# A wider buffer for the memset ahead of each gather in a graph network kernel

## The chip, the cores and the metric

The kernel runs on one core of a Trainium2 chip. The metric is the device time of one execution in microseconds; before the change it is 2177.88 us, the median of three runs (2177.86 to 2180.51).

## The reference, cut to what matters

Two layers run over 3125 nodes with 256 features and 50000 edges sorted by target node. Each layer adds a graph aggregation and a mixer (or attention) to the nodes, and then a mixture of experts. The change touches only the aggregation of the two layers:

```python
# layer 0
agg_h = jax.ops.segment_sum(feat_n[src], dst, num_segments=N)
agg_e = jax.ops.segment_sum(edge_feat, dst, num_segments=N)
in_deg = jax.ops.segment_sum(ones, dst, num_segments=N)
# layer 1
messages = edge_val[:, None] * embeddings[edge_src]
neighbor_emb = jax.ops.segment_sum(messages, edge_dst, num_segments=embeddings.shape[0])
```

## The kernel before

The node rows lie in a table in HBM (`table0`, `table1`). Edges are worked in tiles of 128, one edge on each partition. The first 72 tiles are counted in another way (class `Head`). The other 319 tiles of each layer are worked by class `EdgeSums` in 54 groups (`EG`, numbered from 0), six tiles in a group and one in the last. Per group:

- POOL gathers the source rows of each tile with one indirect DMA (`gather`, L656), 128 rows of 1 KB. Ahead of each gather it writes zeros into a buffer that nobody reads (`rest`, L654), and waits on the semaphore `paused` that this memset raises. So there are 319 memsets and 319 gathers in a layer, 638 of each in all.
- VectorE makes the marks that say which edge belongs to which node (`mark`), TensorE multiplies marks and gathered rows (`products`, L715) and adds the group before with a shift (L719), ScalarE copies the sums out (`move`, L727), and SyncE stores them (`store`).
- The gathered rows lie in a ring of four slots (`RING + 1`). The gather of group g first waits until the products of group g - 4 are done (semaphore `used`, raised at the end of L719).

This work isn't a stage of its own. It is dealt out beside dense work, in six stages that follow one another, each a block whose end is a barrier of all engines: in layer 0 the edge list (group 0 is gathered there), the channels (`qkv_channels`, gathers of groups 1 to 17, products of 0 to 14) and the mixer (`mixer`, gathers 18 to 53, products 15 to 53); in layer 1 the keys (`keys_and_values`, gathers 0 to 5, products 0 to 3), the attention (`attend`, gathers 6 to 22, products 4 to 20) and the feed-forward (`feed_forward`, gathers 23 to 53, products 21 to 53). POOL has hardly anything else to do in these stages. TensorE takes its dense matmuls and the products of the groups in a fixed order, so that whatever stands behind a group's products waits with them. Between layer 0's mixer and layer 1's keys, and after the feed-forward, come stages without this work.

Of the kernel before, what the change touches and what calls it, by code (L numbers as in the profile page):

```python
# [14 lines left out]
P = 128  # L15
# [56 lines left out]
class Chain:  # L72


    def __init__(self, eng, sem, base=0):
        self.eng, self.sem, self.base, self.n = eng, sem, base, 0
# [528 lines left out]
class EdgeSums:  # L605
# [5 lines left out]
    def __init__(self, nc, ctx, tag, edges, table, sums, cleared, width, weighted, edge_rows=None, onehot=None, ring=RING):  # L611
        m = Memory(nc, ctx, tag)
        self.ring = ring
        self.edges, self.table, self.sums, self.cleared = edges, table, sums, cleared
        self.width, self.weighted, self.edge_rows = width, weighted, edge_rows
        self.message = m.sb("message", [P, self.ring * GE * width])
        self.onehot = m.sb("onehot", [P, self.ring * GE * W]) if onehot is None else onehot
        self.shift = m.sb("shift", [P, self.ring * P])
        self.span = m.sb("span", [P, 2 * width])
        self.rest = m.sb("rest", [P, 1])  # L620
        self.partial = m.ps("partial", [P, 512])
        self.paused = m.sem("paused")
        self.gathered, self.featured = ([m.sem(f"{n}{k}") for k in range(ring)] for n in ("gathered", "featured"))
        self.counting, self.marked, self.shifted, self.used, self.moved, self.stored = (
            m.sem(n) for n in ("counting", "marked", "shifted", "used", "moved", "stored"))
# [2777 lines left out]
```

## Time and profile before

| | |
|---|---|
| time, median of 3 runs | 2177.88 us |
| the profiled execution: time, span | 2177.88 us, 2175.8 us |
| busy: TensorE, VectorE, POOL, ScalarE | 1802.7, 1249.2, 984.2, 708.5 us |
| gathers (L656): count, busy, mean | 638, 624.4 us, 979 ns |
| memsets ahead of them (L654): count, busy, mean | 638, 75.6 us, 119 ns |
| granted clock of TensorE, mean | 0.915 |

In the rows below, times are in us unless marked ns, and PE is TensorE, DVE VectorE, ACT ScalarE. A group row of the page reads: line, engine, operation, out<-in, xcount | busy us, mean ns of one | idle time of the engine just before them, and what ended it. In a timeline row the bracket holds the idle time before the instruction and what released it; "issue" is a release that the profile doesn't show, and "PEq L111" or "POOLq L111" is the engine's own sequencer, at the barrier between two stages. In a windows row stand the stretch, its length, and for PE, PEld (weight loads), DVE, ACT and POOL the busy us with the count of instructions, then the clock granted to TensorE (1.00 is full), the busy share of the DMA engines and GB/s. Each fp32 matmul has two records, so six tiles show as x12.

### The profile page before, as it was taken

The numbers are of one execution on the slowest core, as the hardware profiler recorded it, in microseconds if no ns is written. First come the engines' busy times: TensorE is split into PE (matmuls) and PEld (weight loads), VectorE is DVE, ScalarE is ACT, GpSimd is POOL, SyncE is SP. The second block draws the span as 40 slices with busy tenths as digits, with TensorE's granted clock in tenths as the row PEclk, the third lists the DMA queues.
The fourth block names the chain that finished last, engine by engine and source line by source line (L and its number), as shares of the span: only waits on it lengthen the run. The fifth ranks groups of instructions, "written<-read, shape, count | busy, mean of one in ns | idle before, by whom it ended". The sixth has DMA issues, their size and how long they took to land. (4 is left out here: it accounts for less than half of the span.)

```text
span 2175.8 us, 35585 instructions
## 1 busy us (share of the span) xinstructions
PE 1802.7 (83%) x10583; PEld 1413.6 (65%) x10584; DVE 1249.2 (57%) x3264; ACT 708.5 (33%) x1624; POOL 984.2 (45%) x1571
## 2 busy tenths in 40 slices
PE   7499689876485999999975999869999764999976
PEld 5266466554354999999962556546776642888865
DVE  6654796985565454444458657734454575333336
ACT  4222334443530121212127941123322231233324
POOL 0576786785111222222220547878877000455542
PEclk9999899988696999999986899979999886999998
DMA  7565554554641101011114324444444227122234
GB/s 237 153 155 139 151 143 122 148 139 109 252 182 46 37 29 37 30 36 33 33 48 138 97 61 158 114 124 112 137 123 122 86 90 320 56 65 63 65 80 133
DMA packets 171241, 239.50 MB, mean 110 GB/s; under 512 B 74145, under 2 KB 139261, under 8 KB 168692
## 3 DMA queue, kind: packets, MB, share of 16 engines
q0 software_dynamic: 42336, 112.74, 18.4%
q1 hardware_dynamic: 116884, 113.45, 16.1%
q10 hardware_dynamic: 11904, 11.96, 1.7%
q8 instruction: 47, 0.77, 0.1%
q14 instruction: 70, 0.57, 0.1%
HBM read 184.86 MB, written 56.12 MB: 111 GB/s over the span
## 5 line engine op out<-in xcount | busy, mean ns | idle before, releaser
L656 POOL DMA_INDIRECT agg_message<-table,edges_src x638 | 624.4, 979 | 177.7 <-POOL agg_rest L654 172.2
L2825 PEld LDWEIGHTS ex_p_h<-ex_xT,ex_own_up 128*128 128x128 f32 (+1 forms) x2464 | 281.3, 192 | 2.7 <-issue 1.4
L2825 PE MATMUL ex_p_h<-ex_xT,ex_own_up 128*128 128x128 f32 (+1 forms) x2464 | 282.0, 276 | 1.0 <-DVE ex_xT L2876 1.0
L2784 POOL DMA_INDIRECT ex_x<-moe_in,route_token_at x58 | 57.3, 987 | 311.8 <-PE ex_p_x L2815 242.3
L2880 DVE COPY ex_own_up<-moe_up 128x1280 f32 x114 | 100.5, 882 | 168.7 <-PE ex_p_h L2825 167.9
L654 POOL MEMSET agg_rest<- 128x1 f32 x638 | 75.6, 119 | 185.0 <-DMA table<-layer_XN 74.9
L715 PE MATMUL agg_partial<-agg_message,moe_up 128*64 128x321 f32 x638 | 113.7, 495 | 44.2 <-issue 22.0
L2950 POOL DMA_INDIRECT ex_x<-moe_in,route_token_at x66 | 64.3, 975 | 174.1 <-PE ex_p_x L2981 93.8
L2868 ACT ACTIVATE ex_gate_h<-ex_p_h 128x640 f32<-128x640 f32 x56 | 39.4, 704 | 315.3 <-PE ex_p_h L2825 315.3
L3021 ACT COPY ex_own_up<-moe_up 128x1024 f32 x66 | 68.9, 1046 | 209.9 <-PE ex_p_h L2994 169.4
L2994 PEld LDWEIGHTS ex_p_h<-ex_xT,ex_own_up 128*128 128x128 f32 x1024 | 119.3, 195 | 16.2 <-issue 14.9
L2994 PE MATMUL ex_p_h<-ex_xT,ex_own_up 128*128 128x128 f32 x1024 | 124.3, 281 | 4.7 <-issue 1.1
L3045 DVE TENSOR_SCALAR ex_hT<-ex_p_h,ex_up_b 128x128 f32<-128x128 f32 x256 | 72.1, 344 | 90.8 <-PE ex_p_h L2994 90.8
L3003 PE MATMUL ex_p_y<-moe_down,ex_hT 128*128 x512 | 115.8, 379 | 0.0
L727 ACT COPY agg_span<-agg_partial 128x321 f32<-128x321 f32 (+1 forms) x108 | 43.0, 398 | 216.4 <-PE agg_partial L719 201.2
L715 PEld LDWEIGHTS agg_partial<-agg_message,moe_up 128*64 128x64 f32 x638 | 47.6, 151 | 87.8 <-issue 60.0
L3003 PEld LDWEIGHTS ex_p_y<-moe_down,ex_hT 128*128 128x128 f32 x512 | 94.8, 190 | 11.5
L715 PE MATMUL agg_partial<-agg_message,agg_onehot 128*64 128x256 f32 x638 | 86.3, 407 | 19.1 <-PEq L111 8.7
L2793 POOL DMA_INDIRECT moe_out<-ex_y,route_row_at x56 | 56.6, 1012 | 81.8 <-DVE ex_y L2885 77.6
L2174 PE MATMUL ff_p_h<-ff_xT,layer_w 128*128 128x320 f32 x320 | 92.1, 441 | 0.5 <-ACT ff_xT L2105 0.5
L2189 PE MATMUL ff_p_y<-layer_w,ff_hT 128*128 128x256 f32 x400 | 90.2, 379 | 0.9 <-ACT ff_hT L2123 0.9
L719 PE MATMUL agg_partial<-agg_span,agg_shift 128*128 128x321 f32 (+2 forms) x212 | 85.6, 487 | 0.0
(666 smaller groups left out, 3708.3 us busy)
## 6 DMA issues: line engine op xcount, KB each, us to landing
moe_up<-in_f_w SPq DMA_DIRECT2D x8, 1386.0 KB, 20.1
agg_message<-in_edge_rows SPq DMA_DIRECT2D x54, 192.0 KB, 3.9
agg_message<-table,edges_src POOLq DMA_INDIRECT x638
sums<-agg_span SPq DMA_DIRECT2D x107, 80.2 KB
moe_up<-in_f_w SPq DMA_DIRECT2D x4, 2048.0 KB, 14.7
moe_down<-in_f_w SPq DMA_DIRECT2D x4, 2048.0 KB, 31.5
sums<-agg_span SPq DMA_DIRECT2D x107, 64.0 KB
moe0b_down<-in_f_w SPq DMA_DIRECT2D x8, 768.0 KB, 9.3
```

Source lines behind the costliest of these rows:

```text
L654: pool.memset(self.rest[:, :], 0.0).then_inc(self.paused, 1)
L656: pool.indirect_dma_start(out=to[:, k * w:k * w + D], out_offset=None, in_=self.table, in_offset=bass.IndirectOffsetOnAxis(ap=self.edges.s ...
L715: mm = pe.matmul(self.partial[h * W:(h + 1) * W, 0:w], hot[:, k * W:(k + 1) * W], msg[:, k * w:(k + 1) * w], start=(k % RUN == 0), stop=(g ...
L719: mm = pe.matmul(self.partial[to, 0:w], self.slot_shift(g)[:, to], self.held(g - 1), start=False, stop=True)
L2174: mm = pe.matmul(p_h[q % 2][:, s * 512:s * 512 + GH], w1_[:, c * FF + q * P:c * FF + (q + 1) * P], xT[:, c * GN + s * GH:c * GN + (s + 1) ...
L2189: mm = pe.matmul(p_y[n % 2][:, 0:D], hT[:, q * GN + n * P:q * GN + (n + 1) * P], w2_[:, q * D:(q + 1) * D], start=(q == 0), stop=(q == M - 1))
L2825: return pe.matmul(to, own_up[:, o:o + n], xT[:, k * D + c * P:k * D + (c + 1) * P], start=(c == 0), stop=(c == 1))
L2880: dve.tensor_copy(own_up[:, a:b], at(up, e * U0 + a, b - a)).then_inc(up_copied, 1)
L2994: mm = pe.matmul(p_h[k][:, q * P:(q + 1) * P], own_up[k][:, c * H1 + q * P:c * H1 + (q + 1) * P], xT[:, k * D + c * P:k * D + (c + 1) * P] ...
L3003: mm = pe.matmul(p_y[k][:, 0:D], hT[k][:, q * P:(q + 1) * P], at(down, ex[k] * (HQ * D) + q * D, D), start=(q == 0), stop=(q == HQ - 1))
L3021: act.copy(own_up[k][:, :], at(up, expert(act, r, k) * (2 * H1), 2 * H1)).then_inc(up_copied, 1)
L3045: ins = dve.tensor_scalar(hT[k][:, q * P:(q + 1) * P], p_h[k][:, q * P:(q + 1) * P], at(up_b, ex[k] * HQ + q, 1), 0.0, ALU.add, ALU.max)
```

## The change

The buffer that each memset fills becomes 128 elements wide on each partition instead of one, so the memset writes 512 bytes on each partition instead of 4. Number, order and waits of the instructions stay as they are, and nobody reads the buffer.

```diff
         self.span = m.sb("span", [P, 2 * width])
-        self.rest = m.sb("rest", [P, 1])
+        self.rest = m.sb("rest", [P, P])
         self.partial = m.ps("partial", [P, 512])
```

The buffer grows by 508 bytes on each partition; the tensors that the stages of layer 0 allocate behind it lie 480 bytes further on.

On POOL, this is the start of the stream of gathers in layer 0 (`edgelist_widths` is the last small table of the edge list, `agg_rest` the buffer, `agg_message` the ring):

```order
 L288 AFFINE_SELECT edgelist_first<-const_ones 128x128
 L291 MEMSET edgelist_widths 128x1 x12
-L654 MEMSET agg_rest 128x1
-L656 DMA agg_message<-table,edges_src 128x256
-L654 MEMSET agg_rest 128x1
-L656 DMA agg_message<-table,edges_src 128x256
```

```order
+L654 MEMSET agg_rest 128x128
+L656 DMA agg_message<-table,edges_src 128x256
+L654 MEMSET agg_rest 128x128
+L656 DMA agg_message<-table,edges_src 128x256
+L654 MEMSET agg_rest 128x128
```

Only the shape of each memset differs; nothing stands at another place, and the other engines' instructions are the same.

## Rows read from the trace of the kernel before

**Rows 1.** The page, section 5: the gathers and the memsets ahead of them (columns as explained above)
```profile
L656 POOL DMA_INDIRECT agg_message<-table,edges_src x638 | 624.4, 979 | 177.7 <-POOL agg_rest L654 172.2
...
L654 POOL MEMSET agg_rest<- 128x1 f32 x638 | 75.6, 119 | 185.0 <-DMA table<-layer_XN 74.9
```

**Rows 2.** POOL in order of time: start us, us, engine, line, operation [idle before, releaser]
```profile
1428.12 0.11 POOL L654 MEMSET agg_rest<- 128x1 f32 x1
1428.50 0.96 POOL L656 DMA_INDIRECT agg_message<-table,edges_src  x1 [0.27 <-POOL agg_rest L654]
1429.46 0.11 POOL L654 MEMSET agg_rest<- 128x1 f32 x1
```

**Rows 3.** POOL's groups by line and shape: xcount | busy us, mean ns | idle before
```profile
L154 POOL MEMSET const_before<- 128x128 f32 x1 | 0.2, 201 | 0.0
...
L3397 POOL MEMSET const-float32-1.0<- 128x1 f32 x1 | 0.1, 104 | 0.0
```

**Rows 4.** Line 654: duration ns min/median/max; idle before it (us, times) until
```profile
L654 POOL MEMSET agg_rest<- x638: 98/113/478, 67.3 to 1680.5; 128x1 f32 x160
...
  PE agg_partial L719: 26.2, 11
```

**Rows 5.** Order of time, end of the channels stage: POOL, VectorE, TensorE
```profile
211.36 0.10 POOL L654 MEMSET agg_rest<- 128x1 f32 x1 [1.84 <-PE agg_partial L719]
...
225.03 3.92 POOL L656 DMA_INDIRECT agg_message<-table,edges_src  x1 [0.27 <-POOL agg_rest L654]
...
229.33 0.94 POOL L656 DMA_INDIRECT agg_message<-table,edges_src  x1 [0.27 <-DVEq L111]
...
224.64 3.48 DVE L995 TENSOR_TENSOR layer_XN<-layer_XN,mapping_share 128x3200 f32<-128x3200 f32 x1
...
231.40 2.94 PE L715 MATMUL agg_partial<-agg_message,moe_up 128*64 128x321 f32 x10 [6.46 <-PEq L111]
```

**Rows 6.** Mixer: POOL, then TensorE in order of time; engines' busy time in the stretch
```profile
339.71 0.10 POOL L654 MEMSET agg_rest<- 128x1 f32 x1 [8.93 <-PE agg_partial L719]
...
528.68 0.94 POOL L656 DMA_INDIRECT agg_message<-table,edges_src  x1 [1.63 <-issue]
...
531.52 3.48 PE L715 MATMUL agg_partial<-agg_message,moe_up 128*64 128x321 f32 x12 [3.13 <-issue]
...
339.70:531.00 191.30, 149.74 (x872) 103.38 (x870) 164.34 (x320) 90.67 (x226) 150.78 (x278) 0.92 0.55 143
```

**Rows 7.** Attention stage, POOL and then TensorE in order of time
```profile
1326.33 0.10 POOL L654 MEMSET agg_rest<- 128x1 f32 x1 [0.75 <-PE agg_partial L719]
...
1415.11 0.94 POOL L656 DMA_INDIRECT agg_message<-table,edges_src  x1 [0.27 <-POOL agg_rest L654]
...
1431.17 0.94 POOL L656 DMA_INDIRECT agg_message<-table,edges_src  x1 [0.27 <-POOLq L1791]
...
1417.86 1.49 PE L715 MATMUL agg_partial<-agg_message,agg_onehot 128*64 128x256 f32 x6 [2.42 <-DMA agg_message<-table,edges_src]
...
1432.89 1.55 PE L715 MATMUL agg_partial<-agg_message,agg_onehot 128*64 128x256 f32 x6 [8.67 <-PEq L111]
```

**Rows 8.** Feed-forward: POOL, TensorE in order of time; engines' busy time in the stretch
```profile
1663.16 0.94 POOL L656 DMA_INDIRECT agg_message<-table,edges_src  x1 [0.27 <-POOL agg_rest L654]
...
1666.00 1.51 PE L715 MATMUL agg_partial<-agg_message,agg_onehot 128*64 128x256 f32 x12 [1.47 <-issue]
...
1675.92 1.52 PE L715 MATMUL agg_partial<-agg_message,agg_onehot 128*64 128x256 f32 x12 [1.02 <-issue]
...
1432.50:1681.90 249.40, 240.31 (x1159) 169.37 (x1160) 117.29 (x363) 74.86 (x147) 198.40 (x362) 0.97 0.44 126
```

**Rows 9.** POOL in order of time: memsets that were stretched, and what followed one
```profile
236.69 0.48 POOL L654 MEMSET agg_rest<- 128x1 f32 x1
...
1416.06 0.21 POOL L654 MEMSET agg_rest<- 128x1 f32 x1
1416.54 0.94 POOL L656 DMA_INDIRECT agg_message<-table,edges_src  x1 [0.27 <-POOL agg_rest L654]
```

## The prediction, made before the changed kernel had run

> **What bounds the kernel now.** I read the page's groups first. The gather is POOL's largest work: 638 indirect DMAs of 979 ns mean, each behind a small memset of 119 ns mean [rows 1]. The question is whether POOL's pace sets the time anywhere, so the next view is POOL in order of time. Two steps of the stream show the cycle [rows 2]: the memset takes 0.11 us, 0.27 us pass until its semaphore lets the DMA instruction go, that takes 0.96 us (0.94 for most), and the next memset starts at its end. From memset to memset it is 1.34 us, and nothing in it overlaps.
>
> Does POOL wait for anybody? A group's first memset waits for the ring buffer (its slot, used four groups earlier). Over 108 groups the trace has 11 such waits on L719, 26.2 us together [rows 4]. So POOL mostly runs freely, and a longer cycle adds up from one wait to the next. Who waits for POOL? I looked in TensorE's timeline at the stage ends.
>
> Mixer, layer 0: POOL's last ring wait ends at 339.71 (group 30). The last gather of group 52 ends at 529.62 and TensorE starts its products at 531.52, after 3.13 us idle [rows 6]. Is that wait for the gather? The row says only "issue". In the attention stage the same sight is labelled: last gather of a group ends at 1416.05, TensorE starts at 1417.86, released by the gather's DMA [rows 7]. So 1.8 to 1.9 us from a gather's end to the products is what a bare transfer and start take, and group 52 with 1.90 has no slack. The mixer's end hangs on the gather stream.
>
> Attention, layer 1: POOL's last ring wait ends at 1326.33, and its last gather of the stage at 1432.11. TensorE starts the next stage at 1432.89, after 8.67 us at the stage's barrier [rows 7]. POOL arrives last there.
>
> Feed-forward, layer 1: group 50's last gather ends at 1664.10, TensorE starts at 1666.00 after 1.47 us idle [rows 8]: 1.90 again, no slack.
>
> Channels, layer 0: the last gather before the barrier ends at 230.27, TensorE goes on at 231.40 after 6.46 us [rows 5]. POOL is last there too, after a ring wait at 211.36 which absorbs what came before.
>
> **The change part by part.** It adds one thing, 127 more elements per partition in each of 638 memsets. It moves nothing in any queue and adds no wait. The wait that exists (the gather on the memset) has the rest of the stream behind it.
>
> Price of one. The trace has 128x128 f32 memsets on POOL: 201 ns, beside 104 ns for 128x1 [rows 3]. The loop's own memset has a median of 113 ns [rows 4]. From 113 to 201 is 88 ns, from 104 to 201 is 97. I take 0.09 us, since the loop's own value is the nearer row. Upper bound: 201 - 98 (the shortest, rows 4) = 0.103 us. Lower bound: nothing, if the DMA instruction shortens by what the pause grows. Against that stands a memset that was stretched to 0.21 us: the DMA behind it started 0.27 us after its end and took 0.94 us as always [rows 9]. A longer pause was paid in full there, so I stay near the upper end.
>
> Where it counts, from ring wait (which starts afresh relative to TensorE) to the point where TensorE has no slack:
> - Channels, two groups of 6 from 211.36: 12 x 0.09 = 1.1 us. The ring wait there is 1.84 us, and several earlier ones (they are among the 26.2 us of rows 4) take up what groups 1 to 15 add; what could be left over is under 1 us.
> - Mixer, groups 30 to 52, 23 x 6 = 138 gathers: 12.4 us. Between the barrier and group 30 are 12 groups, 72 x 0.09 = 6.5 us, and the ring wait of 8.93 us [rows 6] hides them. Behind group 52 ScalarE and VectorE finish the stage one after the other, with no second path that is later.
> - Attention, groups 10 to 22, 13 x 6 = 78 gathers: 7.0 us at the barrier.
> - Feed-forward, groups 23 to 50, 28 x 6 = 168 gathers: 15.1 us. POOL starts this stage at the barrier, level with TensorE. The last groups don't add to it: group 51 starts 9.9 us after group 50 on TensorE, and POOL needs only 8.8 us for six gathers (249.4 / 181 x 6 = 8.3, plus 0.54) [rows 8], so TensorE is the later one again. At 1675.92 TensorE was idle 1.02 us for something else [rows 8]; it may swallow 1.0.
>
> Costed at nothing: group 0 of layer 0, where VectorE still works on the edge list behind POOL's end, and the six groups of the keys stage, whose products lie far behind their gathers. Uncovered they would be 6 x 0.09 = 0.5 us and 36 x 0.09 = 3.2 us.
>
> Sum: 1.1 + 12.4 + 7.0 + 15.1 = 35.6 us. The profiled execution took 2177.88 us (span 2175.8), the same as the median of the runs. Forecast 2177.9 + 35.6 = 2213.5 us. With 0.103 us for each of the 396 gathers it is 40.8 (2218.7); with 0.088 and less the 1.0 it is 33.8 (2211.7).
>
> Ports. One memset of this loop took 478 ns against the usual 113, beside VectorE's 128x640 work, and one DMA instruction 3.92 us against 0.94, beside a VectorE instruction of 3.48 us [rows 5, 9]. If such hits grew with the memset's size, the mean excess of 21 ns (119 - 98) would double: 0.02 x 396 = 8 us more, 2221.
> The Trainium skill, SBUF — State Buffer, section "SBUF: two separate sides", says that the pair of ports which VectorE and GpSimd share is locked exclusively for a whole instruction, and the loser blocks until it ends. By that rule the stall is what is left of VectorE's instruction, whatever the memset's size, and the sum stays 35.6; the 3.92 us agree with a lock (3.48 and the usual work), and I leave the 8 us to the range. The same rule lets a longer memset hold VectorE off. VectorE is busy 164 of 191 us in the mixer [rows 6]; 138 x 0.09 = 12 us more would still fit into the 27 us idle.
>
> **The rivals.**
> A. TensorE's clock adds to it. Granted clock and idle time go together: 0.92 with 149.7 of 191.3 us busy in the mixer, 0.97 with 240.3 of 249.4 in the feed-forward [rows 6, 8]. The feed-forward would come near 9 in 10 busy. Where TensorE waits for the gather, slower matmuls fill idle time and cost nothing. They cost behind the last bound group: groups 50 and 51 and at least one more of their kind, 9.9 us each, are some 29 us, and a quarter of it at half the clock would add 7 us. Behind group 52 of the mixer the clock was mixed already. Time: 2213.5 + 7 = 2220.5.
> B. Part of the memset is hidden. The hop of 0.27 us from its recorded end to the DMA may run partly beside it; if half the growth is covered, it is 396 x 0.045 = 18 us: 2196. Against it: the hop is 0.27 us behind a memset of 0.11 and behind one of 0.21 [rows 2, 9].
> C. No change: the gather instructions hold a fixed cadence and absorb the pause, 2178. It asks that [rows 9] be chance.
> D. Faster: the pause is there to let the DMA side rest, and a longer one removes all waiting in the DMA instruction. Its mean is 979 ns, its usual value 0.94 us; if growth is absorbed and 0.039 us goes away in each of the 396 that count, it is 15 us less: 2163. It decides if the DMA instruction falls by more than 0.09 us. Nothing seen falls below 0.94, so only 0.04 is there to be had, under half of what the memset costs.
>
> **How the numbers follow.** Forecast (2210 to 2217) 0.70; A 0.15; B 0.09; C 0.04; D 0.02. The range of 8 in 10 takes in the forecast, most of A and the upper part of B: 2205 to 2223. About 0.2% (4.4 us) is what a measurement of this kernel can tell from no change; slower by more than that: 0.70 + 0.15 + 0.09 = 0.94; same 0.04; faster 0.02.
>
> **What would show it.** Right: L654's mean at about 0.21 us, L656 still 979 ns and the hop 0.27; L656 from memset to memset 1.42; the stages longer by 1, 12, 7 and 15 us, all other stages by nothing. Wrong: a shorter DMA instruction (C, D), TensorE at lower clock with a later end than POOL's (A), ring waits that stay as they are with no stage longer (C). It would also be wrong if TensorE's waits at 531.52 and 1666.00 were not for the gather.

## The result, and the profile after

The changed kernel takes 2227.11 us (median of 4, 2226.04 to 2228.98), the kernel before 2178.41 us beside it. The ratio is 1.0231 with a 95% interval of 1.0219 to 1.0244: 48.7 us slower, where I had forecast 35.6 us and a range up to 2223. The direction came as forecast, and so did the places where the gathers hold TensorE up; the size did not. The profiled execution took 2229.18 us with a span of 2227.1, that is 51.3 us more span than the one before.

The groups of the page that answer to [rows 1]:

```profile
L656 POOL DMA_INDIRECT agg_message<-table,edges_src x638 | 633.7, 993 | 177.6 <-POOL agg_rest L654 172.1
...
L654 POOL MEMSET agg_rest<- 128x128 f32 x638 | 143.7, 225 | 164.3 <-DMA table<-layer_XN 74.9
```

The two lines by themselves, durations in ns as minimum/median/maximum:

```profile
L654 POOL MEMSET agg_rest<- x638: 205/219/542, 67.6 to 1734.2; 128x128 f32 x160
...
L656 POOL DMA_INDIRECT agg_message<-table,edges_src x638: 952/954/4146, 68.1 to 1734.7; - x160
```

The memset's mean went from 119 to 225 ns and the gather instruction's from 979 to 993. In order of time the cycle of [rows 2] is now this (columns as there):

```profile
1448.95 0.22 POOL L654 MEMSET agg_rest<- 128x128 f32 x1
1449.44 0.95 POOL L656 DMA_INDIRECT agg_message<-table,edges_src  x1 [0.27 <-POOL agg_rest L654]
1450.40 0.22 POOL L654 MEMSET agg_rest<- 128x128 f32 x1
```

0.22 us of memset, 0.27 us until the DMA instruction goes, 0.95 us for it: 1.445 us from memset to memset (median), where it was 1.329. That is 0.116 us more in each gather; I had put in 0.09.

The four points of [rows 5 to 8] after the change, POOL and TensorE in order of time:

```profile
235.20 0.95 POOL L656 DMA_INDIRECT agg_message<-table,edges_src  x1 [0.27 <-DVEq L111]
...
237.27 1.34 PE L715 MATMUL agg_partial<-agg_message,moe_up 128*64 128x321 f32 x4 [12.37 <-PEq L111]
...
345.91 0.20 POOL L654 MEMSET agg_rest<- 128x128 f32 x1 [2.10 <-PE agg_partial L719]
...
551.24 0.95 POOL L656 DMA_INDIRECT agg_message<-table,edges_src  x1 [1.63 <-issue]
...
554.07 3.19 PE L715 MATMUL agg_partial<-agg_message,moe_up 128*64 128x321 f32 x12 [4.09 <-issue]
...
1462.63 0.95 POOL L656 DMA_INDIRECT agg_message<-table,edges_src  x1 [0.27 <-DVEq L111]
...
1464.36 1.12 PE L715 MATMUL agg_partial<-agg_message,agg_onehot 128*64 128x256 f32 x4 [9.70 <-PEq L111]
...
1715.33 1.48 POOL L656 DMA_INDIRECT agg_message<-table,edges_src  x1 [0.27 <-POOL agg_rest L654]
...
1718.72 2.83 PE L715 MATMUL agg_partial<-agg_message,agg_onehot 128*64 128x256 f32 x12 [2.83 <-issue]
...
1729.99 1.30 PE L715 MATMUL agg_partial<-agg_message,agg_onehot 128*64 128x256 f32 x10 [0.94 <-issue]
```

In this order: the end of the channels (POOL done at 236.15, TensorE on at 237.27, the barrier); the mixer's ring wait at group 30, still there but 2.10 us instead of 8.93; the mixer's group 52 (POOL done at 552.19, products at 554.07); the attention's barrier (POOL done at 1463.58, TensorE on at 1464.36); the feed-forward's group 50 (1716.81, products at 1718.72) and group 51. The lag from a group's last gather to its products is 1.88 and 1.91 us at groups 52 and 50, as before. So TensorE waits for the gathers at the same places, only later.

How much later each stage ends, from TensorE's rows here and in [rows 5 to 8]:

| stage | forecast | measured | from |
|---|---|---|---|
| channels | 1.1 | 5.9 | 237.27 - 231.40 |
| mixer, to group 52 | 12.4 | 16.7 | 554.07 - 531.52 = 22.55, less 5.9 |
| given back from there to layer 1 | 0 | -2.0 | shift of 20.57 at the keys' first products |
| attention | 7.0 | 10.9 | 1464.36 - 1432.89 = 31.47, less 20.57 |
| feed-forward, to group 50 | 15.1 | 21.3 | 1718.72 - 1666.00 = 52.72, less 31.47 |
| group 50 to 51 | 0 | 1.3 | 1729.99 - 1675.92 = 54.07 |
| given back after it | 0 | -2.8 | span 51.3 |

### The profile page after: what moved, and what is told of

Its sections match the earlier page's. It is cut to its first block and busy times, and to the rows that moved or that the text cites. A ratio compares the mean times of both kernels' runs of the same rounds, so it can differ in the third digit from the quotient of the medians.

```text
span 2227.1 us, 35585 instructions
## 1 busy us (share of the span) xinstructions
PE 1809.3 (81%) x10583; PEld 1416.7 (64%) x10584; DVE 1251.1 (56%) x3264; ACT 709.0 (32%) x1624; POOL 1062.2 (48%) x1571
## 5 line engine op out<-in xcount | busy, mean ns | idle before, releaser
L656 POOL DMA_INDIRECT agg_message<-table,edges_src x638 | 633.7, 993 | 177.6 <-POOL agg_rest L654 172.1
L654 POOL MEMSET agg_rest<- 128x128 f32 x638 | 143.7, 225 | 164.3 <-DMA table<-layer_XN 74.9
L715 PEld LDWEIGHTS agg_partial<-agg_message,agg_onehot 128*64 128x64 f32 x638 | 47.0, 147 | 79.8 <-issue 62.3
```

The source lines that it names most:

```text
L654: pool.memset(self.rest[:, :], 0.0).then_inc(self.paused, 1)
L656: pool.indirect_dma_start(out=to[:, k * w:k * w + D], out_offset=None, in_=self.table, in_offset=bass.IndirectOffsetOnAxis(ap=self.edges.s ...
L715: mm = pe.matmul(self.partial[h * W:(h + 1) * W, 0:w], hot[:, k * W:(k + 1) * W], msg[:, k * w:(k + 1) * w], start=(k % RUN == 0), stop=(g ...
```

## The experiments

**The place alone.** The buffer stays 128 wide, the memset writes one element of it. This tells the memset's cost from that of moved tensors.

```diff
+        self.rest = m.sb("rest", [P, P])
+            pool.memset(self.rest[:, 0:1], 0.0).then_inc(self.paused, 1)
```

> The buffer is 128 wide as in the change, the memset writes one element per partition as before. Theory 1 (all of the 48.7 us is POOL's longer cycle): 2178.4 us within 2, memset 113 ns, gather instruction 944 ns, cycle 1.329 us. Theory 2 (part comes from where the tensors lie): the gather instruction stays at the 954 ns of the changed kernel, cycle 1.339 us, and the time is 2182 us or more.

Measured: 2179.21 us against 2179.68 beside it, ratio 0.9995 (0.9985 to 1.0005), memset 113 ns and gather instruction 944 ns in the median. Theory 1 holds; where the tensors lie costs nothing that can be told from 0.15%.

**Four other widths, and the kernel before beside one of them.** Each of these kernels ran once.

```diff
-            pool.memset(self.rest[:, :], 0.0).then_inc(self.paused, 1)
+            pool.memset(self.rest[:, 0:P // 2], 0.0).then_inc(self.paused, 1)    # 64 wide; also 0:8 and 0:2
...
-        self.rest = m.sb("rest", [P, P])
+        self.rest = m.sb("rest", [P, 2 * P])    # 256 wide, with the memset of the change
```

> Memset 64 wide. Linear in the width: memset 166 ns (113 + 63 x 0.835), cycle 1.39 us. The channels' ring waits (8.1 us) hide 102 x 0.06 = 6.1 us, mixer 138 x 0.06 = 8.3, attention 4.7, feed-forward 10, together 23 us: about 2201 us. If the 10 ns of the gather instruction are a step that any wider memset takes, it is at 954 ns here too; if they grow with the width, at 949.

> Memset 256 wide. Linear: memset 326 ns, cycle 1.55 us, 0.223 us more for each gather. Now the ring waits ahead of the mixer's group 30 are used up as well: channels 102 x 0.223 - 8.1 = 14.7, mixer 210 x 0.223 - 9.0 = 37.9, attention 102 x 0.223 - 3.0 = 19.8, feed-forward 37.5, together 110 us less some 5 that the stage ends give back: about 2283 us. If the time were only proportional to the width it would be twice the change's 48.7: 2276 us; the two are close, the stages tell them apart (the mixer by 38, not by 33).

> Memset 8 wide: 113 + 7 x 0.83 = 119 ns. The gather instruction took 944 ns at width 1 and 951, 954 and 951 ns at 64, 128 and 256. If any wider memset makes that step, it is 951 ns here, cycle 1.342 us and 384 x 0.013 = 5 us: 2184 us. If it comes from where in a fixed rhythm the instruction starts, it is another value between 940 and 955; the time is 2180 to 2184 us.

> The kernel before, unchanged, so that its instruction lengths stand beside the next two on the same chip: memset 113 ns, gather instruction 944 to 948 ns, cycle 1.329 to 1.334 us, 2179 us within 3.

> Memset 2 wide. The memset itself should cost 1 ns more than at width 1. If the gather instruction behind it takes some 7 ns more than in the control (as behind widths 8 to 256), any memset wider than one element makes that step: cycle +8 ns, 384 x 0.008 = 3 us, 2182 us. If it takes the control's length, the step comes between 2 and 8 elements: 2179 us.

Lines 654 and 656 of the five, by minimum/median/maximum in ns. The unchanged kernel:

```profile
L654 POOL MEMSET agg_rest<- x638: 98/113/481, 67.9 to 1683.1; 128x1 f32 x160
...
L656 POOL DMA_INDIRECT agg_message<-table,edges_src x638: 940/944/3918, 68.3 to 1683.4; - x160
```

2 wide, the gathers alone:

```profile
L656 POOL DMA_INDIRECT agg_message<-table,edges_src x638: 951/952/3852, 68.1 to 1685.8; - x160
```

8 wide, the gathers alone:

```profile
L656 POOL DMA_INDIRECT agg_message<-table,edges_src x638: 951/951/3795, 68.0 to 1687.3; - x160
```

64 wide:

```profile
L654 POOL MEMSET agg_rest<- x638: 151/165/496, 67.6 to 1708.3; 128x64 f32 x160
...
L656 POOL DMA_INDIRECT agg_message<-table,edges_src x638: 951/951/2967, 68.0 to 1708.7; - x160
```

256 wide:

```profile
L654 POOL MEMSET agg_rest<- x638: 311/325/641, 67.7 to 1789.4; 128x256 f32 x160
...
L656 POOL DMA_INDIRECT agg_message<-table,edges_src x638: 951/951/3621, 68.3 to 1790.0; - x160
```

The memset is a straight line in its width: 113, 165, 219 and 325 ns at 1, 64, 128 and 256, or 0.83 ns for each further element of a partition. The gather instruction is no line at all: 944 ns behind a memset of one element, 951 or 952 behind any wider one, two elements included. So the loop's price has two parts, 106 ns of memset and a step of 7 ns in what stands behind it. What makes the step stays open. The remaining 3 ns (954 in the changed kernel) lie on every gather of that execution: those of the experts, which the change doesn't touch, also read 990 ns in the mean there against 987 in the trace before. The three kernels of the next two experiments have them too, and the one with 192 wide memsets shows both kinds in one execution: 947 ns behind the narrow ones, 954 behind the wide ones, and 990 for the experts. So the step of 7 ns is there within one execution, and the 3 ns come on top of both. What sets executions with and without the 3 ns apart stays open.

The times were 2202.52 us at 64 (expected 2201) and 2283.28 at 256 (expected 2283); 2184.47 at 8 (2184) and 2183.01 at 2 (2182), with the control at 2180.38. Executions of the unchanged kernel alone spread over 6 us, so the times at 2 and 8 tell little; the instruction lengths do. The expectations at 64 and 256 used the forecast's own sum, stage by stage, with the measured price in place of 0.09 and all 102 gathers of the channels against their ring waits; the one at 256 also took off 5 us that the changed kernel had been seen to give back. At 256 the mixer behaved as the sum said: its ring wait at group 30 is gone, and from the channels' end to group 52 TensorE takes 36 us longer than in the kernel before (expected 37.9).

**One partition instead of 128.**

```diff
-            pool.memset(self.rest[:, :], 0.0).then_inc(self.paused, 1)
+            pool.memset(self.rest[0:1, :], 0.0).then_inc(self.paused, 1)
```

> Memset 128 wide on one partition only. If its length goes by the elements per partition: 219 ns, cycle 1.445 us, and the time of the changed kernel, 2227 us. If it goes by bytes in all or by the ports' load: 113 ns and 2179 us.

The memsets of this kernel, by minimum/median/maximum in ns:

```profile
L654 POOL MEMSET agg_rest<- x638: 194/195/568, 67.5 to 1721.9; 1x128 f32 x160
```

Measured: 195 ns, 2216.73 us. Neither of the two: the elements of one partition make most of the length, and 127 more partitions add 24 ns. It was also a run at nearly the price of the forecast. The cycle is 1.421 us, 0.092 more than before, and the time of its one execution is 37.1 us above the 2179.6 beside it. The forecast's sum gives 35.6 us for 0.09. That they agree so well is partly luck: over the four stages the gathers took some 6 us more than 0.092 each, and some 4 us came back at the stages' ends, two terms that the sum doesn't have (both are taken up below).

**Only the gathers that should cost nothing, and only the others.**

```diff
+        self.layer = tag
...
+            wide = g <= 9 or (self.layer == "agg0" and 18 <= g <= 29)    # the other kernel: not (...)
-            pool.memset(self.rest[:, :], 0.0).then_inc(self.paused, 1)
+            pool.memset(self.rest[:, 0:P if wide else 1], 0.0).then_inc(self.paused, 1)
```

> Memset 128 wide only in the 192 gathers that a ring wait follows before TensorE needs them (layer 0 groups 0 to 9 and 18 to 29, layer 1 groups 0 to 9), one wide in the others. Theory 1 (a longer cycle costs only what the ring waits don't hold): POOL works 192 x 0.116 = 22 us longer and nothing of it shows: 2179 us within 3, and the ring waits of the channels fall from 8.1 to about 1.5 us, the mixer's from 8.9 to about 1 us. Rival (the time follows POOL's work): 48.7 x 192 / 638 = 15 us, 2194 us.

> The other 446 gathers have the memset 128 wide, the 192 have it one wide. Theory 1: channels, groups 10 to 17: 48 x 0.116 = 5.6 us, of which the ring waits from group 10 on hold most: +1.4; mixer +16.4, attention +10.9, feed-forward +22.6, some 5 given back at the stage ends as in the changed kernel: 46 us, and with the hidden part alone at 0 the whole (48.7) is more than the sum of its two parts by the 4.5 us of the channels' ring waits, which the two halves use up only together: about 2224. Rival (time follows POOL's work): 48.7 x 446 / 638 = 34 us, 2213.

Measured: the first 2178.01 us, ratio 0.9993 (0.9984 to 1.0003), the second 2226.33 us, ratio 1.0213 (1.0196 to 1.023). So 192 of the 638 wide memsets are free, and the other 446 alone lose 46.7 of the 48.7 us. The time does not follow POOL's work (that would be 2194 and 2213). The line of the memset and what its idle time waited for, in the first (the edit shifts it to line 656); then the ring wait of the mixer's group 30 and TensorE's restart behind the channels:

```profile
L656 POOL MEMSET agg_rest<- x638: 99/114/543, 66.8 to 1680.8; 128x1 f32 x112, 128x128 f32 x48
...
  DMA table<-layer_XN: 74.9, 1
  DMA table<-moe_up: 60.4, 1
  POOLq L111: 19.2, 3
  PE agg_partial L721: 7.5, 3
...
339.55 0.10 POOL L656 MEMSET agg_rest<- 128x1 f32 x1 [1.63 <-PE agg_partial L721]
...
231.77 2.95 PE L717 MATMUL agg_partial<-agg_message,moe_up 128*64 128x321 f32 x10 [7.80 <-PEq L111]
```

Three ring waits of 7.5 us are left of the eleven of 26.2 us [rows 4], and group 30's is 1.63 us of 8.93. The waits in the channels are all gone, where I had expected 1.5 us to be left. TensorE goes on at 231.77 against 231.40. The waits ahead were a store of slack, and this kernel just emptied it. In the changed kernel the groups 10 to 17 draw on the same store after it is empty: from the products of group 9 to that restart it takes 5.9 us longer than the kernel before, while the two halves take 1.3 and 1.6 us longer.

**Without the pause.** This edit starts from the kernel before.

```diff
-            pool.memset(self.rest[:, :], 0.0).then_inc(self.paused, 1)
-            pool.wait_ge(self.paused, self.place(g) - HEAD + n + 1)
```

> Neither memset nor wait ahead of the gathers; all other waits stay. Theory 1 says that the gather instruction keeps its 0.94 us and the cycle falls from 1.33 to about 0.95 us. Then TensorE's waits for the gathers go: up to 27 us in the mixer (11 waits of 1 to 4 us), up to 14 us in the attention, 2 us at the channels' barrier, 2.5 us in the feed-forward, together at most 45 us: 2133 to 2150 us. Rival (the pause gives the gathers time which they take anyway): the instruction grows to about 1.3 us, the cycle stays, and the time is 2178 us or more.

POOL in order of time:

```profile
1401.09 0.95 POOL L654 DMA_INDIRECT agg_message<-table,edges_src  x1 [0.30 <-issue]
1402.34 0.95 POOL L654 DMA_INDIRECT agg_message<-table,edges_src  x1 [0.30 <-issue]
1403.59 0.95 POOL L654 DMA_INDIRECT agg_message<-table,edges_src  x1 [0.30 <-issue]
```

Measured: 2153.67 us, ratio 0.9881 (0.9865 to 0.9898), the fastest kernel of the study and faster than both. The instruction keeps its length (946 ns), but I missed the cycle, and with it the time (2133 to 2150 us): the cycle is 1.25 us and not 0.95, since 0.30 us now stand between two gathers which nothing in the profile explains. Of the pause's 0.384 us only 0.078 had been on top of that gap. The 384 gathers that count in the mixer, the attention and the feed-forward give 30 us at 0.078, and 26.0 were measured.

**A wide memset that nobody waits for.** The gather waits for the memset before the last, and two halves of a buffer are written by turns.

```diff
-        self.rest = m.sb("rest", [P, P])
+        self.rest = m.sb("rest", [P, 2 * P])
...
-            pool.memset(self.rest[:, :], 0.0).then_inc(self.paused, 1)
-            pool.wait_ge(self.paused, self.place(g) - HEAD + n + 1)
+            i = self.place(g) - HEAD + n
+            pool.memset(self.rest[:, i % 2 * P:(i % 2 + 1) * P], 0.0).then_inc(self.paused, 1)
+            if i:
+                pool.wait_ge(self.paused, i)
```

> Memset 128 wide as in the change, in two halves of a buffer by turns, and each gather waits for the memset before the last instead of its own. Theory (the pause costs what lies in series: memset, semaphore, start): without any pause two gathers stood 0.30 us apart; a memset of 0.22 us that nobody waits for fits into that, the cycle is 1.25 us as without a pause, and the time is 2154 us, 73 us less than the changed kernel with the same memsets. Rival (the memset itself takes the time, whoever waits): at least 0.94 + 0.22 + 0.03 us between gathers plus the gap of 0.30, cycle 1.47 us, 2227 us or more.

POOL in order of time (the edit shifts the lines: the gather is line 658 here, and 654 in the kernel without the pause):

```profile
1400.56 0.22 POOL L655 MEMSET agg_rest<- 128x128 f32 x1
1400.94 0.95 POOL L658 DMA_INDIRECT agg_message<-table,edges_src  x1 [0.17 <-POOL agg_rest L655]
1401.90 0.22 POOL L655 MEMSET agg_rest<- 128x128 f32 x1
```

Measured: 2176.05 us, ratio 0.9984 (0.9975 to 0.9994). Both expectations missed: the memset isn't free (the cycle is 1.337 and not 1.25 us), and it doesn't cost its length either (not 1.47). Memsets as long as in the changed kernel run at the time of the kernel before. From a memset's start to the gather's start it is 0.384 us here, and 0.384 us at one element with the wait (113 + 271). So in both kernels the second gather starts 0.38 us behind the memset's start, and a length of 0.11 or of 0.22 us fits into that as long as nobody waits for its end. The wait for its end puts the gather 0.271 us behind that end; at one element this comes to the same 0.384 us, and from there on each nanosecond of memset is paid (0.436 us at 64 elements, 0.490 at 128, 0.596 at 256). That the two are equal at one element by chance, and not by one cause, these runs can't tell.

## Why the forecast was wrong

**The price of one gather: wrong, and this is most of it.** The forecast took 0.09 us "since the loop's own value is the nearer row". That set a wide memset from the start of the program (201 ns) against a narrow one in the loop (113 ns). In the loop each is longer: 219 ns where the program's start has 201, and 113 where it has 104. Like with like the same rows gave 97 ns, a number that the forecast had and passed over. The runs showed 106 ns for the memset, 7 ns in the gather behind it, and 3 ns between the two executions: 0.116 us. My upper bound of 0.103 was therefore no bound, and with it the range ended at 2223, below the 2227.11 measured.

**The channels: the step that "take up what groups 1 to 15 add" failed.** It was right at 0.09 us, but with nothing to spare: the channels' ring waits are 8.1 us, and the 90 gathers of groups 1 to 15 ahead of the last of them add 8.1 us at 0.09 each. At 0.116 the waits run out, and the stage pays for all its 102 gathers less the 8.1 us, 3.8 us instead of 1.1. A store of slack has to be checked at the upper price too.

**VectorE's hits: put at nothing, and they came to some 4 to 6 us.** A hit is a gather instruction that takes longer than usual beside an instruction of VectorE. The forecast left them at nothing, after the Trainium skill's SBUF — State Buffer, section "SBUF: two separate sides" (an exclusive lock, held to the end of the instruction). The traces agree with the lock. Before the change 30 gathers start while VectorE is in a TENSOR_TENSOR of over 1 us with two inputs, and 29 of them end 0.82 us after it, whatever was left of it (the 30th starts together with it and isn't held). After the change it is 0.83 us for 23 of the 24 that start over 0.15 us before its end. One such pair of the attention stage before the change, and one after it:

```profile
1388.00 1.14 POOL L656 DMA_INDIRECT agg_message<-table,edges_src  x1 [0.27 <-POOL agg_rest L654]
...
1386.84 1.48 DVE L1847 TENSOR_TENSOR att_pos<-att_pos,att_neg 128x1280 f32<-128x1280 f32 x1
...
1407.58 2.18 POOL L656 DMA_INDIRECT agg_message<-table,edges_src  x1 [0.27 <-POOL agg_rest L654]
...
1407.45 1.48 DVE L1847 TENSOR_TENSOR att_pos<-att_pos,att_neg 128x1280 f32<-128x1280 f32 x1
```

The first gather started 1.16 us into VectorE's instruction and lost 0.2 us, the second 0.13 us into it and lost 1.2. The 3.92 us of [rows 5] fit as well: 3.09 us were left of VectorE's 3.48, and 0.82 follow. So the step that failed is the one from the lock to a sum that stays the same. The stall doesn't grow with the memset's size, but a longer cycle moves the gathers' starts against VectorE's instructions, and what each loses changes with that. The last three gathers that met line 1847 in the attention took 1.59, 1.14 and 1.14 us before the change and 1.65, 2.18 and 2.18 after it, 2.1 us more together.

On POOL each gather grew by 0.133 us in the channels, 0.119 in the mixer, 0.140 in the attention and 0.127 in the feed-forward, by the time between memsets without the ring waits. What is above 0.116 is 1.7 + 0.4 + 1.9 + 1.8 = 5.8 us. The first two are little more than chance, as the unchanged kernel of the width runs also reads 0.7 and 0.6 us above the trace before in these stages. The last two came again in the kernel with the other 446 gathers wide (1.9 and 2.4 us). The memsets' own excess (mean less median) stayed, 6 ns before and after (the 21 ns of the forecast set the mean against the shortest memset); it is the gather instructions whose excess went from 35 to 39 ns. At width 256 the excess in the feed-forward is smaller than before (7.4 us for the stage against 8.3, the sum of what cycles take above the usual one), at width 2 greater (9.8). So it goes with which instruction of VectorE meets which gather, and not with the memset's size, and the forecast should have kept 2 us a stage for it.

**TensorE's clock (rival A): small.** The granted clock fell from 0.97 to 0.95 in the feed-forward and from 0.95 to 0.91 in the attention. Windows after the change (columns as in [rows 6]): the stretch behind the mixer's group 52, the attention, the feed-forward, the products of its group 50, and 20 us behind the feed-forward:

```profile
553.00:563.00 10.00, 7.88 (x30) 4.27 (x30) 0.87 (x5) 2.13 (x6) 0.63 (x1) 0.83 0.15 40
1346.90:1463.70 116.80, 85.95 (x458) 59.47 (x456) 76.78 (x263) 15.92 (x40) 95.47 (x156) 0.91 0.37 105
1464.00:1735.60 271.60, 245.44 (x1157) 172.58 (x1158) 117.24 (x362) 75.04 (x147) 220.78 (x362) 0.95 0.40 115
...
1718.70:1721.50 2.80, 2.78 (x13) 1.40 (x13) 1.79 (x8) 0.00 (x0) 2.38 (x4) 0.50 0.34 98
...
1754.00:1774.00 20.00, 14.17 (x67) 12.31 (x68) 8.89 (x21) 5.53 (x14) 0.00 (x0) 0.78 0.74 223
```

The attention, the stretch behind the mixer's group 52, and the 20 us behind the feed-forward in the kernel before:

```profile
1326.30:1432.20 105.90, 83.17 (x458) 57.65 (x456) 76.80 (x263) 15.92 (x40) 84.60 (x156) 0.95 0.41 116
530.00:541.00 11.00, 8.80 (x30) 4.69 (x30) 0.42 (x3) 2.13 (x6) 0.95 (x1) 0.69 0.15 39
...
1700.00:1720.00 20.00, 14.18 (x60) 12.08 (x61) 7.56 (x20) 5.16 (x13) 0.00 (x0) 0.71 0.71 223
```

It cost where the forecast said that it could, behind the last bound group, but 1.3 us and not 7. Group 50's products took 2.83 us instead of 1.51, at a granted clock of 0.50, the lower of its two levels (1.2 GHz), and group 51 started 1.3 us later still. Some came back elsewhere, a term that the forecast doesn't have: 2.0 us between the mixer's group 52 and layer 1, and 2.8 us behind the feed-forward. In the first place TensorE has 0.83 of its clock against 0.69 before and is busy 7.88 us instead of 8.80 over the same 30 instructions, which is 0.9 of the 2.0 us. In the second, the first 20 us have a clock of 0.78 against 0.71, and VectorE's and ScalarE's rows there come 1.4 us nearer to those of the trace before. What gave back the rest isn't shown.

**Right:** the four places and what bounds them; that group 0, the keys' groups and the mixer's groups 18 to 29 cost nothing (the kernel with only such gathers wide shows it). Rivals B, C and D fell: the hop stayed at 0.27 us behind a longer memset, and the gather instruction grew rather than shrank.

The account: 35.6 us forecast; 486 gathers (with the channels' 102) at 0.026 us more are 12.6; VectorE's hits 5.8; group 51 1.3 and the later start of the stream 0.4; 4.8 given back. That is 50.9 us, and the two spans differ by 51.3. The medians differ by 48.7: the profiled execution after the change was 2.1 us above its median, the one before 0.5 us below.

## What to carry to other kernels

Price an instruction that repeats from one that stands in the same surroundings, behind the same predecessor; where there is none, take both differences like with like and put the larger into the range. Slack is a store: write down how many microseconds each wait holds and how many instructions draw on it, and ask at the high price too where it runs out, because behind that point the cost is no longer proportional. A transfer's instruction that can be held up by another engine needs a term of its own as soon as the two engines move against each other. And the wait can cost more than the work: without anybody waiting for it, the wide memset here ran at the time of the narrow one.

## What the runs showed of the hardware

- A POOL memset of f32 in this loop takes 113 ns and 0.83 ns for each further element of a partition; on one partition instead of 128 it takes 195 instead of 219 ns.
- Two indirect DMAs with nothing between them on POOL still stand 0.30 us apart (946 ns of instruction, 1.25 us of cycle), so a small instruction between them costs far less than its own length and wait: 0.078 us for 0.384.
- An indirect DMA takes 944 ns behind a memset of one element and 951 behind one of two or more (3 ns more for both in some executions). The cause is open.
- An indirect DMA instruction that starts while VectorE is in a long instruction with two inputs ends 0.82 to 0.83 us after it: 3.92 us instead of 0.94 at most before the change.
